# Key and query parts stored once per part and loaded slot by slot, half of the key work moved into the step loop, and the expert slices cut into halves, in a relative-attention and mixture-of-experts kernel

## What was changed

Each of the three parts of the keys and of the queries is stored once instead of once for each of its slots (six in all for each), and the loads pick the part: six loads, one for each slot, for four heads of keys or for two (at first four) heads of queries. The keys of heads 8 to 15 are projected, split and stored in steps 2 to 11 instead of the prologue. In the prologue, the first heads' loads of queries and keys now stand ahead of the first `skew` store, and the engines' work is put in another order. In the steps, the `tlin` product moves from bank `pk` to `aux`, which it shares with the rows and the near tiles; the experts' slices move from `aux` to `pk`, and each is made in two halves on two successive steps. The value tiles are made three, three and two a step instead of four, four and none. The gathers start one step later. The ones that a memset of VectorE put into `qa_even` come from an input.

```diff
...
@@ -79,7 +80,7 @@
 UW = F // UP
 MOE_KINDS = (("up", 0, 0), ("down", -1, 0), ("up", 0, 1), ("down", -1, 1), ("xin", 1, 0))
 MOE_END = MOE_FROM + 2 * (len(MOE_KINDS) * E + 4)
-GATHER = MOE_END + 4
+GATHER = MOE_END + 5
...
@@ -178,12 +179,17 @@
 def aux_uses(n):
-    return sum(aux_use(m) for m in range(n))
-def aux_use(n):
-    return int(quad_at(n, LROWS) is not None or quad_at(n, LNEAR) is not None or moe_slice(n) is not None)
+    return sum(quad_at(m, LROWS) is not None or quad_at(m, LNEAR) is not None for m in range(n))
+def moe_uses(n):
+    return sum(moe_slice(m) is not None for m in range(n))
+def ql_reads(n):
+    return QL_CHUNKS + max(0, min(n - QL_FROM + 1, STEPS - QL_FIRST * NT))
...
@@ -222,8 +228,8 @@
         sem = lambda name: ctx.enter_context(nc.semaphore(name))
-        opnd_q = dram(nc, "opnd_q", (D, SLOTS, S), BF16)
-        opnd_k = dram(nc, "opnd_k", (D, SLOTS, SW), BF16)
+        opnd_q = dram(nc, "opnd_q", (PARTS, D, S), BF16)
+        opnd_k = dram(nc, "opnd_k", (PARTS, D, SW), BF16)
...
@@ -392,25 +399,35 @@
             def _(sp):
                 def store_k(u, part):
                     sp.wait_ge(k_part[u], part + 1)
-                    first, step, n = slots_of(K_SLOTS, part)
-                    dst = bass.AP(opnd_k.tensor, (u * P * SLOTS + first) * SW, [[SLOTS * SW, P], [step * SW, n], [1, SW]])
-                    sp.dma_start(dst, kpart[u][part][:].rearrange("p (a n) -> p a n", a=1).to_broadcast([P, n, SW])).then_inc(k_out[u], 16)
+                    sp.dma_start(opnd_k[part, u * P:(u + 1) * P], kpart[u][part][:]).then_inc(k_out[u], 16)
                 def store_q(u, part):
                     sp.wait_ge((q_hi, q_mid, q_lo)[part], u + 1)
-                    first, step, n = slots_of(Q_SLOTS, part)
-                    dst = bass.AP(opnd_q.tensor, (u * P * SLOTS + first) * S, [[SLOTS * S, P], [step * S, n], [1, S]])
-                    sp.dma_start(dst, qpart[u][part][:].rearrange("p (a n) -> p a n", a=1).to_broadcast([P, n, S])).then_inc(q_out, 16)
+                    sp.dma_start(opnd_q[part, u * P:(u + 1) * P], qpart[u][part][:]).then_inc(q_out, 16)
                 def store_side(part):
                     sp.wait_ge(s_part, part + 1)
                     sp.dma_start(side_d[PARTS + part], spart[part][:]).then_inc(s_out, 16)
-                def key_rows(hd, n):
-                    return bass.AP(opnd_k.tensor, hd * KR * SW, [[SW, KR], [KR * SW, n], [1, SW]])
-                def query_rows(hd, n):
-                    return bass.AP(opnd_q.tensor, hd * KR * S, [[S, KR], [KR * S, n], [1, S]])
+                def load_key_slot(hd, slot, done):
+                    src = bass.AP(opnd_k.tensor, (K_SLOTS[slot] * D + hd * HD) * SW, [[SW, HD], [HD * SW, GH], [1, SW]])
+                    sp.dma_start(keys[slot:KR:SLOTS, hd % (2 * GH):hd % (2 * GH) + GH, PAD:], src).then_inc(done, 16)
+                def load_query_slot(hd, n, slot, done):
+                    src = bass.AP(opnd_q.tensor, (Q_SLOTS[slot] * D + hd * HD) * S, [[S, HD], [HD * S, n], [1, S]])
+                    to = (qa_even, qa_odd)[hd // GH % 2]
+                    sp.dma_start(to[slot:KR:SLOTS, hd % GH:hd % GH + n], src).then_inc(done, 16)
+                def load_key_side(hd, done):
+                    src = bass.AP(side_d.tensor, (PARTS * SIDE + SIDE_K + hd) * S, [[SIDE * S, PARTS], [S, GH], [1, S]])
+                    sp.dma_start(keys[ROW_W:K_ALL, hd % (2 * GH):hd % (2 * GH) + GH, PAD:PAD + S], src).then_inc(done, 16)
...
@@ -427,26 +444,14 @@
                 def load_keys():
                     sp.wait_ge(k_out[0], 16 * PARTS)
-                    sp.dma_start(keys[0:KR, 0:GH, PAD:], key_rows(0, GH)).then_inc(k_in, 16)
+                    for slot in range(SLOTS):
+                        load_key_slot(0, slot, k_in)
                 def load_queries():
...
@@ -463,17 +468,29 @@
                     sp.dma_start(fq[:], src).then_inc(skew_in[hd % NSK], 16)
                 def group_loads(g, n):
-                    order = [("q", 0), ("q", 1), ("q", 2), ("k", 0), ("k", 1), ("k", 2), ("q", 3), ("k", 3)]
-                    if n < len(order):
-                        what, j = order[n]
-                        ge(sp, tpy_done, NT * (GH * (g - 2) + j + 1))
-                        if g == 1 and n == 0:
-                            sp.wait_ge(late_set, 1)
-                        if what == "q":
-                            load_q(GH * g + j)
-                        else:
-                            load_k(GH * g + j)
+                    for j, first in ((0, 0), (1, 8)):
+                        if first <= n < first + 4:
+                            hd, at, done = GH * g + 2 * j, n - first, qa_in[g % 2][j]
+                            if at == 0:
+                                ge(sp, tpy_done, NT * (GH * (g - 2) + 2 * (j + 1)))
+                                if g == 1 and j == 0:
+                                    sp.wait_ge(late_set, 1)
+                            if at < 3:
+                                load_query_slot(hd, 2, 2 * at, done)
+                                load_query_slot(hd, 2, 2 * at + 1, done)
+                            else:
+                                load_query_side(hd, 2, done)
+                    at = n - 14
+                    if 0 <= at < SLOTS:
+                        if at == 0:
+                            ge(sp, tpy_done, NT * GH * (g - 1))
+                        if at == 0 and g == 2:
+                            sp.wait_ge(k_out[1], 16 * PARTS)
+                        load_key_slot(GH * g, at, ka_in[g % 2])
+                    elif at == SLOTS:
+                        load_key_side(GH * g, ka_in[g % 2])
                 def moe_loads(n):
                     ahead = moe_slice(n + 3)
...
@@ -532,6 +549,9 @@
                     for part, at in ((0, 3), (1, 5), (2, 6)):
                         if n == at:
                             store_q(1, part)
+                    for part, at in ((0, 7), (1, 9), (2, 11)):
+                        if n == at:
+                            store_k(1, part)
                     moe_loads(n)
...
@@ -557,8 +578,8 @@
                 load_x(0, 0)
                 store_x(0, 2)
                 load_x(0, 1)
+                store_x(1, 0)
                 load_x(0, 2)
-                store_x(1, 0)
                 store_x(1, 1)
                 load_x(1, 0)
                 store_x(1, 2)
@@ -566,30 +587,24 @@
                 load_x(1, 2)
                 store_q(0, 0)
                 store_k(0, 0)
+                store_q(0, 1)
+                store_k(0, 1)
+                store_q(0, 2)
+                store_k(0, 2)
+                sp.wait_ge(rows_set, 1)
+                load_queries()
+                load_keys()
                 skew_store(0)
-                store_k(1, 0)
-                store_q(0, 1)
-                store_q(0, 2)
-                store_k(0, 1)
-                store_k(0, 2)
-                store_k(1, 1)
-                store_k(1, 2)
                 sp.wait_ge(zero_out, 16 * ZERO_DMAS)
                 skew_load(0)
                 store_side(0)
                 store_side(1)
                 skew_store(1)
-                sp.wait_ge(rows_set, 1)
-                sp.wait_ge(qa_set, 1)
-                load_queries()
-                load_keys()
                 store_side(2)
                 skew_store(2)
                 sp.wait_ge(s_out, 16 * PARTS)
-                src = bass.AP(side_d.tensor, (PARTS * SIDE + SIDE_K) * S, [[SIDE * S, PARTS], [S, GH], [1, S]])
-                sp.dma_start(keys[ROW_W:K_ALL, 0:GH, PAD:PAD + S], src).then_inc(w_row_in, 16)
-                src = bass.AP(side_d.tensor, 0, [[SIDE * S, 2 * PARTS], [S, GH], [1, S]])
-                sp.dma_start(qa_even[ROW_M:ROW_W], src).then_inc(q_in, 16)
+                load_key_side(0, w_row_in)
+                load_query_side(0, GH, q_in)
                 for n in range(END + 1):
                     step(n)
@@ -615,9 +630,12 @@
                     step(n)
@@ -615,9 +630,12 @@
                     if ql_tile(n):
                         hd, t = ql_tile(n)
                         if t == 0 and hd >= GH:
-                            pe.wait_ge(qa_in[hd % (2 * GH)], 32 * ((hd // GH + 1) // 2))
-                        pe.wait_ge(ql_ready, QL_CHUNKS + n - QL_FROM)
-                        t_.matmul(pk[:, 0:NXT], qa_of(hd)[0:KR, t * P:(t + 1) * P], tabq[:], start=True, stop=True).then_inc(ql_done, 1)
+                            pe.wait_ge(qa_in[hd // GH % 2][hd % GH // 2], 16 * (SLOTS + 1) * ((hd // GH + 1) // 2))
+                        if n == QL_FROM:
+                            pe.wait_ge(lsub_ready, 1)
+                        pe.wait_ge(ql_ready, ql_reads(n - 1))
+                        ge(pe, aux_free, aux_uses(n + 1))
+                        t_.matmul(aux[:, 0:NXT], qa_of(hd)[0:KR, t * P:(t + 1) * P], tabq[:], start=True, stop=True).then_inc(ql_done, 1)
                 def fold_chunk(k):
...
```

(119 more changed lines are left out.)

129 lines of the change are left out of this document (61 added, 68 removed).

## What the kernel has to compute

```python
x = L0_attn_x                                  # [8, 1024, 256] f32
xn = (x - mean(x)) / sqrt(var(x) + 1e-5)
# attention: 16 heads of 16, positions clipped to +-64
rel = clip(r[:, None] - r[None, :], -64, 64) + 64
q, k, v = (einsum('bsd,de->bse', xn, W).reshape(B, S, 16, 16).transpose(0, 2, 1, 3) for W in (Wq, Wk, Wv))
a_q, a_k, a_v = Eq[rel], Ek[rel], Ev[rel]
logits = (einsum('bhld,bhmd->bhlm', q, k) + einsum('bhld,lmd->bhlm', q, a_k)
          + einsum('bhmd,lmd->bhlm', k, a_q) + einsum('lmd,lmd->lm', a_q, a_k)) / 4
attn = softmax(logits)
att = einsum('bhlm,bhmd->bhld', attn, v) + einsum('bhlm,lmd->bhld', attn, a_v)
# experts: 8 of them, top 2, capacity 128, F = 1024
probs = softmax(xn @ w_router)                 # dispatch and combine by the rank of each token at its expert
h = gelu(einsum('gech,ehf->gecf', expert_in, wi))
ffn = combine of einsum('gecf,efh->gech', h, wo)
y = x + att + ffn
```

## Baseline

| what | value |
|---|---|
| time, median of 3 runs (lowest, highest) | 538.91 us (538.46, 542.36) |
| the profiled execution's own time | 534.48 us |
| its span, slowest core | 532.7 us |
| spans of the 8 cores | 526.7 to 532.7 us |
| mean granted TensorE clock, by core | 0.907 to 0.917 |
| TensorE, VectorE, ScalarE, GpSimd busy | 423.6, 336.9, 304.8, 273.4 us |
| DMA moved | 97.66 MB, mean 183 GB/s |

### Its profile

How to read it: one execution, slowest core, us unless ns; L and a number is a source line. 1 busy time by engine, 2 the same in 40 slices (tenths; PEclk the granted TensorE clock), 3 DMA queues, 4 the chain that set the end, 5 groups by cost and what they waited for, 6 DMA issues and landing times.

```text
span 532.7 us, 14944 instructions; the slowest of 8 cores (526.7 to 532.7 us)
## 1 busy us (share of the span) xinstructions
PE 423.6 (80%) x5446; PEld 329.7 (62%) x5446; DVE 336.9 (63%) x760; ACT 304.8 (57%) x736; POOL 273.4 (51%) x426
## 2 busy tenths in 40 slices
PE   0967249837879977999899998899899989988726
PEld 0525249515546766778777777777777767756514
DVE  7779056478558674676665758367666676666116
ACT  1355033445557764677666666566676676777602
POOL 6000000663886674656666566465756644699321
PEclk9967558986799998999999999899999999999867
DMA  7377959166546558968576697956766547646852
GB/s 209 138 220 236 306 154 266 33 213 194 181 128 205 166 130 236 253 209 237 185 221 181 163 271 196 285 158 181 244 182 206 162 140 207 204 130 100 61 63 80
DMA packets 106954, 97.66 MB, mean 183 GB/s; under 512 B 6943, under 2 KB 92074, under 8 KB 106749
## 3 DMA queue, kind: packets, MB, share of 16 engines
q1 hardware_dynamic: 105347, 93.57, 60.6%
q0 software_dynamic: 1536, 3.15, 5.1%
HBM read 51.17 MB, written 46.56 MB: 183 GB/s over the span
## 4 chain that ended last, share of the span: by engine, by line
PE 52%; DVE 13%; issue 10%; POOL 7%; DMA 6%; ACT 5%; DVEq 2%; SPq 2%; POOLq 1%; another core or an unknown queue 0%; ACTq 0%
PE po L698 10%; PE lg L649 7%; PE tpy L673 6%; PE aux L737 6%; PE aux L745 5%; PE tpx L659 5%; POOL spread L1174 3%; PE aux L723 2%; DMA skew<-tlin 2%; PE lg L763 2%; DMA opnd_k<-klo 2%; PE tpy L659 2%; POOL bandu L1096 2%; DVE least L1449 2%; ACT probT L1030 2%
## 5 line engine op out<-in xcount | busy, mean ns | idle before, releaser
L1096 POOL TENSOR_TENSOR bandu<-fold,consts 128x256 f32<-128x256 f32 x128 | 99.1, 780 | 83.5 <-DVE nmax L1460 82.2
L1019 ACT ACTIVATE probT<-tpx 128x512 f32<-128x512 f32 x128 | 77.1, 602 | 68.0 <-PE tpx L659 59.4
L1460 DVE CUSTOM_DVE_ANT_0 lg<-lg,bandu,least 128x512 f32<-128x512 f32 x128 | 97.1, 759 | 23.2 <-DVE least L1449 13.3
L1184 DVE SCALAR_TENSOR_TENSOR tlin<-consts,pk 128x128 f32<-128x128 f32 x116 | 40.0, 350 | 95.1 <-PE pk L620 88.0
L1449 DVE TENSOR_REDUCE least<-lg 128x1 f32<-128x512 f32 x128 | 87.5, 683 | 11.8 <-PE lg L649 11.8
L1035 ACT ACTIVATE prob<-lg,nmax 128x256 f32<-128x256 f32 x128 | 63.0, 492 | 24.6 <-DVE nmax L1460 24.0
L698 PE MATMUL po<-probT,vals 128*18 128x128 f32 x2048 | 73.2, 278 | 3.1 <-issue 3.1
L673 PE MATMUL tpy<-consts,prob 128*128 128x128 f32 x256 | 57.2, 307 | 19.8 <-ACT probT L1030 19.0
L698 PEld LDWEIGHTS po<-probT,vals 128*18 128x18 f32 x2048 | 52.1, 99 | 16.1 <-issue 12.1
L1029 ACT ACTIVATE probT<-tpy 128x256 f32<-128x256 f32 x128 | 49.9, 390 | 16.2 <-remote 6.8
L649 PE MATMUL lg<-keys,qa_even 96*128 96x128 bf16 (+7 forms) x232 | 50.0, 300 | 8.9 <-DVE least L1449 6.3
(11 more groups left out here) (218 smaller groups left out, 827.9 us busy)
## 6 DMA issues: line engine op xcount, KB each, us to landing
skew<-tlin SPq DMA_DIRECT2D x32, 512.0 KB, 5.3
prow<-prob SPq DMA_DIRECT2D x96, 128.0 KB
fq<-skew SPq DMA_DIRECT2D x16, 512.0 KB, 6.4
near<-prow SPq DMA_DIRECT2D x64, 128.0 KB
wi<-in_wi SPq DMA_DIRECT2D x16, 512.0 KB, 5.8
xn<-in_wo SPq DMA_DIRECT2D x16, 512.0 KB, 6.1
keys_x<-opnd_x SPq DMA_DIRECT2D x12, 288.0 KB, 5.3
prow<-prob SPq DMA_DIRECT2D x32, 96.0 KB
```

The lines of the kernel that those rows point to most:

```text
L1019: a.activation(places(NT // 2, NT), tpx[:], ACT.Exp, scale=-1.0).then_inc(tpx_read, 1)
L1096: p.tensor_tensor(bandu[:, n % NF, 0:WIN].rearrange("p (a c) -> p a c", a=2), fold[:, hd, t].rearrange("p (a c) -> p a c", a=1).to_broadca ...
L1460: v.tensor_tensor_reduce(yb, yb, bandu[:, n % NF], 1.0, found, ALU.add, ALU.min, accum_out=nmax[:, n % NM:n % NM + 1]).then_inc(max_ready, 1)
```

## On the chip

The edit saved 3.5% of the run time.

The changed kernel took 520.75 us (median of 4 runs, 516.84 to 524.52) against 540.08 us (538.46 to 542.36) for the kernel before beside it: a ratio of 0.9647, 95% interval 0.9595 to 0.970. It is 3.5% faster. The profiled execution took 519.28 us, with a span of 517.5 us.

What follows compares the result with a forecast made beforehand. It took DMA traffic to bound the prologue and a nearly full TensorE the steps. Prologue gain of 14 to 18 us, less 2 to 4, plus about 2, less 1 to 2: net 14, 538.9 to about 525 us, range 515 to 535.

Steps and rivals of the forecast that it cites:

- a prologue freed of DMA bytes: Prologue: fewer store bytes ahead of the fold, plus first loads running during the fold, gain 14 to 18 us.
- the first steps: Steps 2 to 9: projection, evacuations, splits and subtractions for heads 8 to 15 give back 2 to 4 us.
- more even steps: Steps: halved experts and values 3-3-2 take some of TensorE's 22 us of waits, gaining 2 to 5 us.
- the waits of a shared bank: Steps: rows and near tiles wait 64 times for VectorE's read of the previous step's product; counted against the even steps' gain.
- the end: End of the kernel: gathers one step later cost 1 to 2 us.
- the two subtractions of 1.2 us: Prologue: the second half's share of krest and klo, 1.2 us each, leaves.
- The loop: Steps: even steps' gain against the shared bank's waits, together about +2 us of gain.
- one term of bytes: Prologue stores ahead of the fold: 3.3 MB gone at 218 to 273 GB/s, some 12 to 15 us.
- the fold would start near 58 us: Prologue: the fold was expected to start near 58 instead of 72 us.
- the second wait: Prologue: 11.86 us on a queue of skew stores and first loads; loading during the fold could give back 2 to 5 us.
- TensorE mostly idle up to 95 us: Prologue, up to about 95 us: bound by DMA traffic, with TensorE mostly idle.
- sign of being wrong: Steps: shared bank stalls TensorE 0.3 us or more in each of 64 places; about 545 us, slower given 0.05.

## Afterwards

### Why the prediction was right on the sum, and which terms were off

The prediction was 525 us, with 515 to 535 us as its range: 14 to 18 us from a prologue freed of DMA bytes, 2 to 4 us given back in the first steps, about 2 us from more even steps less the waits of a shared bank, 1 to 2 us lost at the end. Measured were 520.75 against 540.08 us, and 516.69 against 536.11 us in a second group of runs; in the traces the span is 16.7 us shorter, where 14 were forecast.

That the sum came so near is in part luck. The prologue, up to the first of the 128 steps (step 0), gave 15.1 us, inside the 14 to 18, but as 18.1 us at the fold, where 14 were expected, less 3.0 us behind the fold, where 2 to 5 were expected as a gain. (The prediction's own terms for the prologue, 12 to 15 and 2 to 5 us, add up to 14 to 20, and to more with the two subtractions of 1.2 us that it names.) The loop gave three times what it was given.

**The main cause: the fold's evacuation starts 18 us earlier.** This evacuation is VectorE's copy of the folded position term of the keys out of PSUM, and the fold's products wait for it. It starts only when the last parts of keys and queries have landed in DRAM, and the DMA queue was full of bytes ahead of that. The kernel before, between 54 and 70 us, core 3 (PE, PEld, DVE, ACT, POOL busy, PEclk, DMA share, GB/s):

```profile
54.00:58.00 4.00, 3.06 (x29) 2.79 (x27) 0.00 (x0) 0.00 (x0) 0.00 (x0) 0.50 1.13 321
58.00:62.00 4.00, 0.00 (x0) 0.00 (x0) 0.00 (x0) 0.00 (x0) 0.00 (x0) 0.50 1.08 363
62.00:66.00 4.00, 0.00 (x0) 0.00 (x0) 0.00 (x0) 0.00 (x0) 0.00 (x0) 0.50 1.07 230
66.00:70.00 4.00, 0.00 (x0) 0.00 (x0) 0.00 (x0) 0.00 (x0) 0.00 (x0) 0.50 1.07 320
```

The compute engines stand still for twelve microseconds and the DMA share is at its top: a wait on bytes. From the first part store (48.4 us) to the last landing (72.1 us) the kernel before moves 7.0 MB in all, part stores and the rest; the changed kernel has 1.6 MB of part stores and needs 8.8 us (44.8 to 53.6 us), with 2.3 MB moved in all from 43 us on. As medians of the cores in the profiled executions the fold starts at 53.0 instead of 71.1 us and step 0, the first of the 128 steps, at 80.0 instead of 95.1 us.

Of the 18.1 us at the fold, 6.5 come with the second half of the keys (the kernel before without it starts the fold at 64.6 us), 8.5 with the six stores and the queue order (both put back in the changed kernel: 61.5 us), and 3.1 are left.

How the 15.1 us at step 0 divide, if the effects of single edits may be summed: with the six stores and the old queue order both put back the changed kernel reaches step 0 at 86.3 us, so these two are worth 6.3 us (the six stores alone 4.1, the order alone nothing, 2 us their interaction). Taking the second half of the keys out of the kernel before brought its step 0 from 95.1 to 90.1 us, 5.0 us. The 3.8 us that remain were not tried one by one. Some 2 us of them stand in the traces from the start: the first transposes begin at 11.7 to 13.1 us, by core, instead of 14.2 us, and VectorE has no 1.76 us memset of `qa_even` ahead of its statistics.

**What the prediction had as one term of bytes** (3.3 MB, 12 to 15 us) was right in the mechanism and near in size for the fold, and it held that the fold would start near 58 us; it started at 53.0. It left out the megabyte of the skew store, which had stood ahead of the last key stores, and the earlier start.

**The step that failed: the second wait.** The prediction read 11.86 us of waiting on the landing of a `skew` store (the position term of the queries, on its way to DRAM) in the chain of waits, and counted 2 to 5 us for letting the first loads of queries and keys run while the fold is computed. The stretch from the start of the fold to step 0 did not get shorter but longer, 24.0 to 27.0 us, and with the loads put back behind the fold step 0 came no later (79.8 against 80.0 us).

One reason is that TensorE computes the fold in the same microseconds. The prediction called TensorE mostly idle up to 95 us, but its busy time there is 55.5 us (core 3), and 21.0 of the 23 us from 72 us on. From its start to the start of its last evacuation the fold takes 22.2 us in the kernel before and 24.0 and 22.7 us in the two executions of the changed kernel. The kernel before, then the kernel after, same columns as above:

```profile
80.00:88.00 8.00, 8.00 (x103) 8.00 (x101) 5.30 (x12) 2.60 (x5) 0.00 (x0) 0.99 1.07 246
88.00:92.00 4.00, 4.00 (x45) 4.00 (x43) 2.21 (x5) 1.35 (x3) 0.00 (x0) 0.59 1.10 320
```

```profile
62.00:66.00 4.00, 4.00 (x54) 3.83 (x51) 3.70 (x10) 1.76 (x3) 0.00 (x0) 1.00 0.84 252
66.00:70.00 4.00, 4.00 (x23) 4.00 (x23) 1.03 (x2) 0.00 (x0) 0.00 (x0) 0.54 0.15 13
70.00:74.00 4.00, 4.00 (x40) 4.00 (x38) 1.19 (x2) 1.17 (x2) 0.00 (x0) 0.50 0.98 263
74.00:77.50 3.50, 3.50 (x41) 3.50 (x40) 2.34 (x10) 1.32 (x3) 0.00 (x0) 0.64 1.14 349
```

What released the first scores of step 0, in the kernel before, the kernel after, and the kernel after with the old queue order (cores 3, 1 and 3):

```profile
94.87 0.81 PE L649 MATMUL lg<-keys,qa_even 105*128 105x512 bf16 x4 [0.77 <-ACT fold L930]
81.57 1.44 PE L667 MATMUL lg<-keys,qa_even 105*128 105x512 bf16 x4 [3.21 <-DMA qa_even<-side_d]
77.57 0.81 PE L667 MATMUL lg<-keys,qa_even 105*128 105x512 bf16 x4 [0.77 <-ACT fold L962]
```

In the kernel before it was ScalarE's copy of the fold's last product, 0.77 us behind that product. The `skew` landing that the chain names released only a memset of GpSimd, and the work behind the memset stood another 0.67 us for the fold (core 3). So on this core the wait of 11.86 us had nothing to give.

The other reason is that the new order made a wait of its own. In the changed kernel the scores wait for `qa_even<-side_d`, the last rows of the query operand, on seven of the eight cores in the first execution and on all eight in the second, and TensorE stands idle for 0.8 to 5.7 us ahead of them. From the start of the fold's last evacuation to step 0 it takes 3.3 and 4.1 us in the two executions of the changed kernel, 3.2 to 5.1 us in every kernel of this study with the new order, and 1.8 us in all four with the old one. SyncE's queue shows where the time goes (the changed kernel, core 1, 44 to 82 us):

```profile
SPq L466 <- DMA skew<-tlin: 6.5, 1, 6.5
```

The first `skew` store now stands behind the loads and is issued at 59.5 us. SyncE waits for its landing before it issues the load of the skewed term, until 67.4 us, and the stores of the side rows stand behind that wait; the DMA moves 13 GB/s from 66 to 70 us. With the old order that store is issued at 43.8 us and SyncE's wait is 1.9 us. So the new order starts the fold 2.4 us earlier and loses that again behind it.

**The first steps** gave back 3.7 us between step 0 and step 16 (56.5 to 60.2 us), within the 2 to 4 us predicted. That it is the key work of heads 8 to 15 (three evacuations on ScalarE, where the prediction counted four) was argued from where it stands, and not tried alone.

**The term that was mis-sized: the loop.** The prediction set 2 to 5 us of gain from even steps against the waits of the shared bank, in all about 2 us. Steps 32 to 112 took 6.3 us less, 251.8 to 245.5 us, and both terms behind it are far larger. With whole slices on the odd steps, everything else as in the changed kernel, the stretch took 259.0 us. So halving is worth 13.5 us, and the rest of what changed in the steps (the two banks swapped, the readers one step later; not tried one by one) costs about 7 to 10 us against the kernel before (251.8 us, and 249.0 in the one with half the keys). Whole slices on the even steps took 254.3 us. Of the 13.5 us, then, 4.7 come with the work lying on even steps, where it covers the copy out of the shared bank (that wait is 15.4 us with slices on the odd steps, 3.0 on the even ones, 4.8 with halves), and 8.8 are left, which is put down to the even load: with whole slices on the even steps the scores wait 10.2 us on VectorE's minimum, with halves 3.2 us. The prediction priced the halves by the waits that TensorE had in the kernel before, 22 us in 240 of which it took a small part, and did not see that the halves also pay for the bank that it counted separately. It also had that wait the other way round: it let the rows and the near tiles wait for VectorE's read of the product, but in the traces the product waits for ScalarE's copies of the rows and near tiles, and no wait of the rows or the near tiles for that read stands in the lists of the cores 1, 3 and 5. Its sign of being wrong, 0.3 us or more in each of 64 places, is close to what whole slices on the odd steps show, 38 waits of 0.4 us. Without the halves the change would have been worth nothing: 533.92 against 533.36 us, ratio 1.0018. The split of the value tiles had no part in that (259.0 and 259.1 us with whole slices); with halves it was not tried.

The product and ScalarE's copies must take turns in the bank, and the kernel orders this with semaphores. The Trainium skill, "PSUM — Partial Sum Buffer", section "PSUM bank collisions raise a hardware error", says that the hardware does not arbitrate between two engines in one bank and quadrant, and reports an error instead. No run here shows that error; what the traces show is the price of the ordering, the waits of 15.4 and 4.8 us.

**The end** cost 2.1 us behind step 112, against 1 to 2 us predicted for the gathers one step later; no run puts the gathers back.

### What to carry to other kernels

When a chain of waits ends a stage with a DMA, look at what the engines do in the same window: engines at rest beside a full DMA share (here 54 to 70 us of the kernel before) are time that fewer bytes give back, while a full TensorE beside it (80 to 94 us) leaves only the small difference between the two ends. Look also at what released the first instruction of the next stage on each engine (above, ScalarE and not the DMA). When a transfer is moved forward in a queue that also waits, see what now stands behind the wait: here the loads came earlier and the side rows, which step 0 needed as well, came later. Bytes ahead of a landing that gates a stage count whoever sends them: copies of the same part, results that are needed much later, and the second half of an operand all stood in the same queue. A bank that two streams share costs a wait wherever the work between one stream's write and the other's is short; put other work there before judging the sharing, and test the two as a pair.

### What the runs showed of the hardware

The granted clock of TensorE fell from 1.00 to 0.54 and 0.50 in the changed kernel between 66 and 74 us although TensorE was busy in all of the time (4.00 of 4.00 us), and it was 0.50 from 54 to 74 us in the kernel before, where TensorE had almost nothing to do from 58 us on. These are its two levels, 2.4 and 1.2 GHz. What TensorE ran as the clock fell was a batch of 32 f32 products with 8 columns each; the same batch stands in the kernel before, and there the granted clock is 0.98 from 84 to 88 us and 0.59 from 88 to 92 us. The batch in both, before first:

```profile
83.32 3.69 PE L826 MATMUL aux<-wall,xnT 128*128 128x8 f32 x32
64.63 5.40 PE L854 MATMUL aux<-wall,xnT 128*128 128x8 f32 x32
```

That the batch brings the clock down is not shown: no run moves it or leaves it out. The Trainium skill, "TensorE: Matmul & The Clock Gate", section "Part 1: The HAM clock gate", says that "the default state is throttled, and activity releases the throttle". The idle stretch of the kernel before agrees, 0.50 with 0.00 us busy; the half clock beside a full TensorE in the changed kernel is not what busy time alone would lead one to expect.
